# One core, eight pairs of images: GpSimd's combining step six slots later, the first norm's products one in two slots, and the first pair's steps in another order

## The chip, the cores and the metric

The kernel runs on one core of a Trainium2 chip. The metric is the device time of one execution in microseconds; lower is better. Before the change three runs gave a median of 1038.35 us (1036.5 to 1043.99).

## The reference, cut to what matters

The input x has 16 images of 64 channels and 56 x 56 points, all float32. In order:

- a layer norm over the 64 channels of each point; a frequency mask of it that leaves one term, summed over the image; two small matrices and a sigmoid make of that one gate per image and channel; x becomes x + gate * normed
- a second layer norm over the channels of each point, whose result (3136 points per image, 64 wide) is the token that the experts see
- a router (64 to 8) with softmax, of which the two largest weights are kept
- eight experts: gelu(token @ W1 + b1) @ W2 + b2, 64 to 128 to 64, each multiplied by the token's weight for it (zero for six of the eight) and summed onto x

```python
x = x + conv_ref(ln_c(x))          # gate per image and channel
t = tokens(x)
out = t + sum_e we[:, None] * (gelu(ln_t(t) @ w1_e + b1_e) @ w2_e + b2_e)
```

## The kernel before

**Tiling.** Two images stand side by side on the 128 partitions (2 x 64 channels); there are 8 such pairs. A pair's 3136 points are cut into 7 chunks of 448. One *slot* is one expert on one chunk, so a pair takes 56 slots (`BODY`) and the whole 448.

**The body of a slot.** TensorE multiplies the chunk with the expert's first matrix (`z`, line 973), two slots together at each even slot; ScalarE takes the gelu into `g` (L561); TensorE multiplies with the second matrix (`y`, L1115), three slots after `z`, two slots together at each odd slot; VectorE adds the bias and multiplies by the token's weight, which stands copied over the 64 channels in `wb` (`wy`, L720). The products of two experts are summed by GpSimd (L543, experts 0+1 and 2+3 of a chunk), and VectorE adds six sums per chunk onto `x1` (the joins, L801, 7 to 12 slots after the chunk's first slot). `y` has two banks: TensorE may not write the next but one product before VectorE has read this one, so a late VectorE stops TensorE within two slots.

**The preparation of a pair** runs beside the body of the pair before it: load of x; `center1` (TensorE subtracts the channel mean, ScalarE copies and squares, L568 and L573); `var1` (TensorE sums the squares, in two groups of four and three chunks; ScalarE copies the sums to `vr1`); `vstore1`, `vload1` (a DMA to DRAM and one back, which spread the sums over all partitions as `vt1`); `pow1a`, `pow1b` (GpSimd raises them to -1/2, L485, and after the last forms `twice` and `base`); `rstore1`, `repeat1` (DMAs that copy the result over the channels, into `rb`); `norm1` (VectorE, L860, the products with their sums); `total`, `hidden`, `out`, `gate` (the small matrices, L867 to L891); `square2`; `add1` (L873); `var2`, `vstore2`, `vload2` (three sums per point, loaded as `vt2`); `combine` (five short GpSimd operations, L499 to L503) and `pow2a`, `pow2b` (L511), which make the second norm's factor; `rstore2`, `repeat2`; `norm2` (GpSimd, L537); `logits`, `turn_l`, `route0` to `route7` (VectorE mostly), `weights` (GpSimd, L521), `turn_w`, `wstore` and `repeat` (DMAs that fill `wb` for a chunk, L441).

**What sets the order.** `schedule()` gives each step of each pair a slot, and each engine runs through all slots in order, and within a slot through its steps in the order in which its `slot` function lists them. A slot is no time: an engine goes on as soon as the semaphores of its next instruction allow. All DMAs are issued by SyncE's queue (SP), in its own order of the slots. For pairs 2 to 7 a step's slot is `t0` plus a number, with `t0 = 56 r - LEAD`. Pair 1 uses the same numbers with a shift for late ones; pair 0 has a list of its own and its own way (row sums and a Newton iteration on VectorE, `rows1`, `rows2`, `combine_rows`, in place of DMAs and GpSimd), at negative slots. The preparation of pair 1 up to `repeat1` stands there too. Routing of pair 0 has three groups: chunk 0, chunks 1 and 2, chunks 3 to 6.

Within a slot GpSimd's order is: pow1, combine, pow2, weights, norm2, the sum of products (L543). SP's is: store, load, vstore1, vload1, rstore1, repeat1, vstore2, vload2, rstore2, repeat2, wstore, repeat.

Of the kernel before, what the change touches and what calls it, by code (L numbers as in the profile page):

```python
# [14 lines left out]
IMG = 2  # L15
# [26 lines left out]
LEAD = 96  # L42
# [5 lines left out]
SPREAD = 4  # L48

# [10 lines left out]
def schedule():  # L60

    at = {}
    for r in range(1, PAIRS):
        t0 = BODY * r - LEAD
        for k in range(CH):
            at["load", r, k] = t0 + 2 * k
            at["center1", r, k] = t0 + 13 + 2 * k
            at["norm1", r, k] = t0 + 41 + k
            at["add1", r, k] = t0 + 52 + 2 * k
            at["square2", r, k] = t0 + (48 + k if k < 4 else 50 + k)  # L70
            at["norm2", r, k] = t0 + 70 + k
        for name, when in (("total", 48), ("hidden", 49), ("out", 50), ("gate", 51)):
            at[name, r, 0] = t0 + when
        for name, when in (("var1", (20, 26)), ("vstore1", (21, 27)), ("vload1", (24, 29)), ("pow1a", (29, 31)),
# [3 lines left out]
                           ("logits", (74, 79)), ("turn_l", (75, 80)), ("weights", (84, 94)), ("turn_w", (86, 96)),  # L78
                           ("wstore", (87, 97))):
            for i, w in enumerate(when):  # L80
                at[name, r, i] = t0 + w
        for n in range(8):
            at[f"route{n}", r, 0] = t0 + 76 + n
            at[f"route{n}", r, 1] = t0 + 85 + n
# [6 lines left out]
    for name, r, i in list(at):  # L91
        if r == 1 and name not in ("repeat", "store") and at[name, r, i] > BODY - LEAD + 40:
            at[name, r, i] += 4
    at["repeat", 1, 0] += 2


    for k in range(CH):
        at["center1", 0, k] = -100 + k
        at["norm1", 0, k] = -88 + k
        at["square2", 0, k] = -88 + k  # L100
        at["add1", 0, k] = -77
        at["norm2", 0, k] = -71 if k == 0 else -69
    for name, slots in (("rows1", (-93,)), ("spread1", (-89,)), ("total", (-81,)), ("hidden", (-80,)), ("out", (-79,)),
                        ("gate", (-78,)), ("rows2", (-77,)), ("combine_rows", (-76,)), ("fold", (-73,)),
                        ("spread2", (-72,)), ("logits", (-70, -66, 6)), ("turn_l", (-68, -58, 7)),
                        ("turn_ahead", (-65,)), ("weights", (-59, -49, 16)), ("turn_w", (0, 4, 18)),
                        ("spread_w", (1, 1, 3, 3)), ("wstore", (0, 4, 18)), ("repeat", (1, 5, 6, 18, 20)),
# [6 lines left out]
    for name, slots in (("load", (-101,) * 7), ("center1", (-92, -91, -90, -85, -84, -83, -82)), ("var1", (-75, -74)),  # L114
                        ("vstore1", (-75, -74)), ("vload1", (-73, -72)), ("pow1a", (-72, -70)), ("pow1b", (-71, -69)),
                        ("rstore1", (-68, -66)), ("repeat1", (-67, -65))):
# [5 lines left out]
def build(nc, x, se_w1, se_w2, mask, gate_w, gate_b, W1, b1, W2, b2, ident, ident_h, codes, halves, out):  # L122
# [7 lines left out]
    with ExitStack() as ctx:  # L130
# [105 lines left out]
        pool_steps = sem("pool_steps")  # L236
# [85 lines left out]
        def turn_l_bank(r, gi):  # L322

            return cen if (r, gi) == (0, 1) else misc
# [7 lines left out]
        def _(sp):  # L332
            def slot(m):
# [74 lines left out]
                for r, gi in due(m, "wstore"):  # L408
# [10 lines left out]
                    if rest:  # L419
                        sp.dma_start(rows[128 * whole:128 * whole + rest, :], wgt_t[0:rest, whole, :]  # L420
# [42 lines left out]
        def _(pool):  # L463
# [14 lines left out]
            def slot(m):  # L478
# [673 lines left out]
```

## Time and profile before

| what | value |
|---|---|
| median of 3 runs | 1038.35 us |
| the profiled execution: its own time | 1040.4 us |
| its span, first to last instruction | 1038.2 us |
| TensorE busy | 916.6 us, 88% |
| VectorE busy | 664.6 us, 64% |
| ScalarE busy | 550.7 us, 53% |
| GpSimd busy | 390.7 us, 38% |
| DMA, share of 16 engines | 64.7% |
| mean granted TensorE clock | 0.953 of full speed |
| start of the first slot's `z` | 51.9 us |
| length of the body of pair 0, 1, 2, 3 | 154.9, 122.6, 122.9, 123.9 us |
| length of the body of pair 4, 5, 6, 7 (with the end) | 122.4, 122.9, 114.4, 102.4 us |

Times in the views are microseconds from the first instruction. A row of the timeline gives the start, how long the group of instructions took, engine, line, operation, output<-inputs, shapes and count, and in brackets the idle time of the engine just before with what ended it. In the list of waits a row gives who waited for whom: total us, how often, the longest.

### The profile page before, as it was taken

To read this page: it belongs to the slowest core of one execution; us is meant where nothing else is said; L and a number is where in the kernel's file an instruction comes from. 1 tells how busy PE (TensorE), PEld (TensorE's weight loads), DVE (VectorE), ACT (ScalarE), POOL (GpSimd) and SP (SyncE) were. 2 spreads that over 40 slices of the span, in tenths; PEclk is the share of its full clock that TensorE was granted. 3 is DMA by queue.
4 is the path that set the end of the run, shared out by engine and by line. 5 is a ranking of instruction groups with operands and counts; after the bars stand their busy time and mean duration, and the time that the engine had idled before them with its cause. 6 is when DMAs were issued, how large, how long until landed. Compare 5 with 4: busy or idle time off the path is not lost.

```text
span 1038.2 us, 14665 instructions
## 1 busy us (share of the span) xinstructions
PE 916.6 (88%) x4644; PEld 322.3 (31%) x4644; DVE 664.6 (64%) x1300; ACT 550.7 (53%) x729; POOL 390.7 (38%) x348
## 2 busy tenths in 40 slices
PE   7678769899799979999699997999979997999997
PEld 3342223233233323333233332333223332333332
DVE  5548444886477754786448864578547775586666
ACT  4244436465465635656365563655546563455553
POOL 0221073523625255441546245171362525521111
PEclk9888979999899989999899998999989999999999
DMA  6055764497737968188773978459782795848650
GB/s 159 3 133 138 163 155 113 112 227 178 182 75 152 233 166 192 37 190 197 171 179 77 205 176 194 112 122 222 178 186 66 162 221 122 187 101 191 155 121 27
DMA packets 52930, 155.22 MB, mean 150 GB/s; under 512 B 25712, under 2 KB 41592, under 8 KB 45944
## 3 DMA queue, kind: packets, MB, share of 16 engines
q1 hardware_dynamic: 52856, 154.31, 64.7%
q8 instruction: 38, 0.62, 0.3%
q14 instruction: 36, 0.29, 0.1%
HBM read 138.78 MB, written 15.50 MB: 149 GB/s over the span
## 4 chain that ended last, share of the span: by engine, by line
PE 49%; issue 15%; DMA 12%; POOL 10%; DVE 7%; SPq 5%; ACT 2%; DVEq 0%; POOLq 0%; ACTq 0%
PE z L973 20%; PE y L1115 20%; DMA vt<-v_rows 8%; DMA v_rows<-vr 4%; POOL r L485 4%; POOL wy L543 3%; SPq L384 3%; DVE wy L720 3%; PE cen L1102 2%; POOL r L511 1%; DVE x L801 1%; SPq L441 1%; PE misc L1048 1%; DVE xs L860 1%; PE misc L938 1%
## 5 line engine op out<-in xcount | busy, mean ns | idle before, releaser
L561 ACT ACTIVATE g<-z,b1t 128x896 f32<-128x896 f32 x448 | 434.8, 1004 | 377.7 <-PE z L973 377.7
L720 DVE SCALAR_TENSOR_TENSOR wy<-y,b2t,wb 128x448 f32<-128x448 f32 x448 | 304.1, 680 | 271.7 <-PE y L1115 269.2
L1115 PE MATMUL y<-g,w 128*64 128x448 f32 x1792 | 397.6, 561 | 67.1 <-DVE wy L720 66.7
L973 PE MATMUL z<-xs,w1c 64*128 64x448 f32 x1792 | 409.9, 577 | 0.0
L543 POOL TENSOR_TENSOR wy<-wy 128x448 f32<-128x448 f32 x112 | 149.5, 1335 | 381.7 <-DVE wy L720 381.7
L801 DVE TENSOR_TENSOR x<-x,wy 128x448 f32<-128x448 f32 x336 | 212.1, 631 | 74.2 <-POOL wy L543 74.0
L973 PEld LDWEIGHTS z<-xs,w1c 64*128 64x128 f32 x1792 | 158.2, 191 | 248.8 <-issue 172.9
L1115 PEld LDWEIGHTS y<-g,w 128*64 128x64 f32 x1792 | 111.7, 138 | 301.7 <-issue 169.0
L485 POOL TENSOR_TENSOR r<-vt,neg_half 128x14 f32<-128x14 f32 (+2 forms) x28 | 75.0, 2687 | 51.8 <-DMA vt<-v_rows 51.8
L511 POOL TENSOR_TENSOR r<-vt,neg_half 128x14 f32<-128x14 f32 (+2 forms) x28 | 65.6, 2351 | 1.1
L537 POOL TENSOR_TENSOR xs<-x,rb 128x448 f32<-128x448 f32 x49 | 60.0, 1253 | 0.6 <-DMA rb<-r_rows 0.6
L499 POOL TENSOR_TENSOR cross<-vt,twice 128x28 f32<-128x28 f32 (+1 forms) x14 | 4.9, 348 | 113.0 <-DMA vt<-v_rows 113.0
L521 POOL TENSOR_TENSOR wgt<-wsel,z_rec 112x128 f32<-112x128 f32 (+2 forms) x32 | 14.2, 469 | 83.5 <-DVE wsel L786 83.5
L1102 PE MATMUL cen<-x,cmat 128*64 128x448 f32 x176 | 43.8, 577 | 0.0
L873 DVE SCALAR_TENSOR_TENSOR x<-xs,gate,x 128x448 f32<-128x448 f32 x56 | 43.7, 789 | 0.0
L860 DVE SCALAR_TENSOR_TENSOR xs<-xs,rb 128x448 f32<-128x448 f32 x49 | 35.8, 731 | 0.0
L568 ACT ACTIVATE xs<-cen 128x448 f32<-128x448 f32 x43 | 23.4, 544 | 11.2 <-PE cen L1102 11.0
L590 ACT ACTIVATE sq<-xs 128x448 f32<-128x448 f32 x49 | 28.0, 571 | 0.0
L750 DVE RECIPROCAL rden<-th 112x256 f32<-112x256 f32 (+3 forms) x17 | 24.8, 1461 | 0.1
L573 ACT ACTIVATE sq<-cen 128x448 f32<-128x448 f32 x43 | 23.5, 547 | 0.0
L633 ACT ACTIVATE ex<-rden,neg_one 112x256 f32<-112x256 f32 (+3 forms) x17 | 8.0, 471 | 23.6 <-DVE rden L750 23.4
L1010 PE MATMUL misc<-sq,scol 128*32 128x448 f32 x98 | 13.4, 549 | 6.2 <-issue 6.1
(138 smaller groups left out, 362.0 us busy)
## 6 DMA issues: line engine op xcount, KB each, us to landing
wb<-w_rows SPq DMA_DIRECT2D x108, 896.0 KB, 10.5
x<-in_x_dram SPq DMA_DIRECT2D x56, 224.0 KB, 5.7
rb<-r_rows SPq DMA_DIRECT2D x28, 448.0 KB, 6.1
out_dram<-x SPq DMA_DIRECT2D x56, 224.0 KB, 10.4
rb<-r_rows SPq DMA_DIRECT2D x28, 336.0 KB, 4.8
wb<-w_rows SPq DMA_DIRECT2D x12, 224.0 KB, 4.6
v_rows<-vr SPq DMA_DIRECT2D x56, 7.0 KB
v_rows<-vr SPq DMA_DIRECT2D x56, 5.2 KB
```

The costliest lines, as they stand in the source:

```text
L485: nc.gpsimd.tensor_tensor(r1[:, c0:c0 + n], vt1[:, c0:c0 + n], neg_half[:, 0:n], ALU.pow).then_inc(r1_ready, 1)
L511: nc.gpsimd.tensor_tensor(r2[:, gi, c0:c0 + n], vt2[:, gi, 0, c0:c0 + n], neg_half[:, 0:n], ALU.pow).then_inc(r2_ready, 1)
L537: nc.gpsimd.tensor_tensor(xs[:, r % XBUF, k, :], x1[:, r % XBUF, k, :], rb[:, k * N:(k + 1) * N], ALU.mult).then_inc(xs_ready, 1)
L543: nc.gpsimd.tensor_tensor(wy[:, e, :], wy[:, e, :], wy[:, e - 1, :], ALU.add).then_inc(paired, 1)
L561: nc.scalar.activation(g[:, m % GBUF, :, :], z[:, m % 2, :, 0:N], ACT.Gelu, bias=b1t[:, e:e + 1]).then_inc(gelu_done, 1)
L720: nc.vector.scalar_tensor_tensor(out=wy[:, e, :], in0=y[:, e % 2, 0:N], scalar=b2t[:, e:e + 1], in1=wb[:, j % WBUF, e, :], op0=ALU.add, op ...
L801: nc.vector.tensor_tensor(x1[:, r % XBUF, k, :], x1[:, r % XBUF, k, :], wy[:, e, :], ALU.add).then_inc(added, 1)
L860: nc.vector.scalar_tensor_tensor(out=xs[:, r % XBUF, k, :], in0=xs[:, r % XBUF, k, :], scalar=1.0, in1=scales, op0=ALU.mult, op1=ALU.mult, ...
L873: nc.vector.scalar_tensor_tensor(out=x1[:, r % XBUF, k, :], in0=xs[:, r % XBUF, k, :], scalar=gate[:, 0:1], in1=x1[:, r % XBUF, k, :], op0 ...
L973: last = nc.tensor.matmul(z[:, s % 2, i, 0:N], w1c[part, e, :], xs[part, r % XBUF, k, :], start=True, stop=True)
L1102: last = nc.tensor.matmul(center1_bank(r, k)[part], cmat[:, part], x1[:, r % XBUF, k, :], start=True, stop=True)
L1115: last = nc.tensor.matmul(y[i * C:(i + 1) * C, s % 2, 0:N], w2[:, e, :], g[:, s % GBUF, i, :], start=True, stop=True)
```

## The change

`LEAD` goes from 96 to 106, so `t0` is ten slots earlier, and the numbers of the steps behind the first norm grow. In slots relative to 56 r this puts, for pairs 2 to 7: load to repeat1 10 earlier; norm1 from one per slot at -55 to -49 to one in two slots at -65 to -53; total to vload2 4 earlier; combine and pow2 2 later (so six slots more lie between vload2 and combine: 7 in place of 1); rstore2 and repeat2 1 to 2 later; norm2, logits, routing, weights, turn_w, wstore 1 later. Relative to the pair in work this moves pow1 of the next pair to slots -21 to -18, among norm2 (-25 to -19), and norm1 of the next pair to -9 to +3, among the routing of the second group (-10 to -3).

For pair 1 norm1 stands at slots 3 to 9 (before 5 to 11), total to var2 2 earlier, combine 4 later (26 and 30), norm2 and all behind it 3 later, the first fill of `wb` at slot 54 (before 51).

For pair 0: the row sums of the first norm are taken chunk by chunk as each square is ready; one row product is formed earlier; three row steps wait for two of three sums; gate times normed is formed by ScalarE (into `wy`) and added by GpSimd, where VectorE did both; ScalarE's copies and squares for chunks 3 to 6 of pair 1 come behind (`take1`); norm2 of chunks 3 to 6 is interleaved with the routing of chunk 0; the routing of chunks 1 and 2 comes into slots 0 to 3 and its logits into a bank of `y`.

```diff
-LEAD = 96
+LEAD = 106
+SECOND_LATER = 6
...
-            at["norm1", r, k] = t0 + 41 + k
-            at["add1", r, k] = t0 + 52 + 2 * k
-            at["square2", r, k] = t0 + (48 + k if k < 4 else 50 + k)
-            at["norm2", r, k] = t0 + 70 + k
-        for name, when in (("total", 48), ("hidden", 49), ("out", 50), ("gate", 51)):
+            at["norm1", r, k] = t0 + 41 + 2 * k
+            at["add1", r, k] = t0 + 58 + 2 * k
+            at["square2", r, k] = t0 + (54 + k if k < 4 else 56 + k)
+            at["norm2", r, k] = t0 + 81 + k
+        for name, when in (("total", 54), ("hidden", 55), ("out", 56), ("gate", 57)):
...
-                           ("var2", (53, 57)), ("vstore2", (54, 58)), ("vload2", (57, 61)), ("combine", (58, 62)),
-                           ("pow2a", (59, 63)), ("pow2b", (60, 64)), ("rstore2", (63, 66)), ("repeat2", (64, 67)),
-                           ("logits", (74, 79)), ("turn_l", (75, 80)), ("weights", (84, 94)), ("turn_w", (86, 96)),
-                           ("wstore", (87, 97))):
+                           ("var2", (59, 63)), ("vstore2", (60, 64)), ("vload2", (63, 67)), ("combine", (70, 74)),
+                           ("pow2a", (71, 75)), ("pow2b", (72, 76)), ("rstore2", (74, 78)), ("repeat2", (75, 79)),
+                           ("logits", (85, 90)), ("turn_l", (86, 91)), ("weights", (95, 105)), ("turn_w", (97, 107)),
+                           ("wstore", (98, 108))):
...
-        if r == 1 and name not in ("repeat", "store") and at[name, r, i] > BODY - LEAD + 40:
-            at[name, r, i] += 4
-    at["repeat", 1, 0] += 2
+        if r == 1 and name not in ("repeat", "store", "norm1") and at[name, r, i] > BODY - LEAD + 40:
+            at[name, r, i] += SECOND_LATER
     for k in range(CH):
+        at["norm1", 1, k] = 3 + k
+    for k in range(RING):
+        at["repeat", 1, k] = max(at["repeat", 1, k], at["wstore", 1, 0])
...
+                        ("spread2", (-82,)), ("norm2", (-81, -79, -79, -76, -74, -68, -68)),
+                        ("logits", (-80, -76, 6)), ("turn_l", (-78, 0, 7)),
+                        ("turn_ahead", (-73,)), ("weights", (-69, 3, 16)), ("turn_w", (1, 4, 18)),
+                        ("spread_w", (1, 1, 5, 5)), ("wstore", (1, 4, 18)), ("repeat", (2, 5, 6, 18, 20)),
+                        ("route0", (-77, 1, 8)), ("route1", (-76, 1, 9)), ("route2", (-75, 1, 10)),
...
+    for k in range(3, CH):
+        at["take1", 1, k] = -86
...
+                for r, k in due(m, "add1"):
+                    if r == 0:
+                        pool.wait_ge(gated, k + 1)
+                        nc.gpsimd.tensor_tensor(x1[:, 0, k, :], x1[:, 0, k, :], wy[:, k, :], ALU.add).then_inc(x1_ready, 1)
...
+                for r, _ in due(m, "rows2"):
+                    act.wait_ge(gate_ready, 1)
+                    for k in range(CH):
+                        if k == 4:
+                            act.wait_ge(rows2_psum, 3)
+                            nc.scalar.activation(u_row, cen[:, 0:HALF], ACT.Square).then_inc(mean_squared, 1)
+                        nc.scalar.activation(wy[:, k, :], xs[:, 0, k, :], ACT.Copy, scale=gate[:, 0:1]
+                                             ).then_inc(gated, 1)
+                for r, k in due(m, "center1") + due(m, "take1"):
+                    if r == 1 and k >= 3 and not due(m, "take1"):
+                        continue
...
-            def sum_rows(bank, window, source):
+            def sum_rows(bank, window, source, ready=None):
                 for k in range(CH):
+                    if ready is not None:
+                        pe.wait_ge(ready, k + 1)
...
-                    pe.wait_ge(sq1_ready, CH)
-                    sum_rows(misc[:, 0:HALF], hsel, square_of).then_inc(rows1_psum, 1)
+                    sum_rows(misc[:, 0:HALF], hsel, square_of, sq1_ready).then_inc(rows1_psum, 1)
```

## Rows read from the trace of the kernel before

**Rows 1.** The list of waits: who waited for whom, total us, times, longest.
```profile
POOL cross L499 <- DMA vt<-v_rows: 113.0, 13, 20.5
PE y L1115 <- DVE wy L720: 66.7, 16, 14.5
```

**Rows 2.** Timeline of GpSimd at the second combine of one pair.
```profile
752.45 0.23 POOL L499 TENSOR_TENSOR cross<-vt,twice 128x21 f32<-128x21 f32 x1 [7.30 <-DMA vt<-v_rows]
...
756.07 1.13 POOL L543 TENSOR_TENSOR wy<-wy 128x448 f32<-128x448 f32 x1
```

**Rows 3.** Chain of waits, 725 to 765 us: start, us, what.
```profile
740.18 0.49 SPq L441
...
742.44 9.94 DMA vt<-v_rows
```

**Rows 4.** Timeline of TensorE behind the second combine, two pairs.
```profile
138.76 1.76 PE L1115 MATMUL y<-g,w 128*64 128x448 f32 x4 [14.51 <-DVE wy L720]
140.45 3.36 PE L973 MATMUL z<-xs,w1c 64*128 64x448 f32 x8
...
635.64 1.76 PE L1115 MATMUL y<-g,w 128*64 128x448 f32 x4 [6.54 <-DVE wy L720]
637.33 3.12 PE L973 MATMUL z<-xs,w1c 64*128 64x448 f32 x8
640.38 0.97 PE L1102 MATMUL cen<-x,cmat 128*64 128x448 f32 x4
```

**Rows 5.** Timeline of TensorE: its pace where it waits for nothing.
```profile
952.95 1.77 PE L973 MATMUL z<-xs,w1c 64*128 64x448 f32 x8
...
956.31 1.77 PE L973 MATMUL z<-xs,w1c 64*128 64x448 f32 x8
```

**Rows 6.** Windows: length, busy PE, PEld, DVE, ACT, POOL; granted clock; DMA share, GB/s.
```profile
124.00:146.80 22.80, 8.29 (x26) 2.43 (x24) 5.81 (x10) 3.54 (x5) 13.85 (x16) 0.63 0.59 146
...
698.60:821.50 122.90, 111.32 (x552) 38.20 (x550) 80.26 (x156) 68.58 (x91) 53.34 (x46) 0.97 0.71 162
```

**Rows 7.** Timeline of TensorE: its smaller stops.
```profile
92.16 0.19 PE L1021 MATMUL misc<-ydc,sew1b 128*8 128x1 f32 x2 [4.63 <-DVE ydc L869]
92.28 3.26 PE L1115 MATMUL y<-g,w 128*64 128x448 f32 x8
...
196.62 0.60 PE L1071 MATMUL misc<-idf,wgt 112*128 112x112 f32 x2 [2.43 <-POOL wgt L521]
197.16 3.00 PE L1115 MATMUL y<-g,w 128*64 128x448 f32 x8
...
690.72 0.97 PE L1115 MATMUL y<-g,w 128*64 128x448 f32 x4 [1.49 <-DVE wy L720]
...
715.28 0.19 PE L1021 MATMUL misc<-ydc,sew1b 128*8 128x1 f32 x2 [1.15 <-DVE ydc L869]
```

**Rows 8.** Timeline of GpSimd: the pows of pow1, norm2, and pows alone.
```profile
45.67 9.14 POOL L485 TENSOR_TENSOR r<-vt,neg_half 128x14 f32<-128x14 f32 x4 [44.65 <-DMA vt<-v_rows]
...
644.83 6.29 POOL L537 TENSOR_TENSOR xs<-x,rb 128x448 f32<-128x448 f32 x5
...
677.93 2.97 POOL L485 TENSOR_TENSOR r<-vt,neg_half 128x14 f32<-128x14 f32 x1
...
682.04 6.27 POOL L485 TENSOR_TENSOR r<-vt,neg_half 128x14 f32<-128x14 f32 x2
```

**Rows 9.** DMA issues: what, count, KB each, median us from issue to landing.
```profile
wb<-w_rows SPq DMA_DIRECT2D x108, 896.0 KB, 10.5
...
rb<-r_rows SPq DMA_DIRECT2D x28, 336.0 KB, 4.8
...
w_rows<-wgt_t SPq DMA_DIRECT2D x8, 112.0 KB, 1.8
```

**Rows 10.** Timelines of ScalarE and of TensorE in the start.
```profile
28.81 0.23 ACT L616 ACTIVATE gth<-misc 128x1 f32<-128x1 f32 x1
...
30.17 6.05 PE L938 MATMUL misc<-g,wb 128*32 128x224 f32 x56 [3.50 <-DVE wb L891]
```

More of the change, by code:

```diff
@@ L103, in schedule @@
[L103 to L107, printed above, removed]
[3 rows of a table removed]
+        at["norm1", 1, k] = 3 + k
@@ new lines, in schedule @@
+    for k in range(RING):
+        at["repeat", 1, k] = max(at["repeat", 1, k], at["wstore", 1, 0])
+    for k in range(CH):
+        at["center1", 0, k] = -110 + k
+        at["norm1", 0, k] = -98 + k
+        at["square2", 0, k] = -98 + k
+        at["add1", 0, k] = -87
+    for name, slots in (("rows1", (-103,)), ("spread1", (-99,)), ("total", (-91,)), ("hidden", (-90,)), ("out", (-89,)),
+                        ("gate", (-88,)), ("rows2", (-87,)), ("combine_rows", (-86,)), ("fold", (-83,)),
+                        ("spread2", (-82,)), ("norm2", (-81, -79, -79, -76, -74, -68, -68)),
+                        ("logits", (-80, -76, 6)), ("turn_l", (-78, 0, 7)),
+                        ("turn_ahead", (-73,)), ("weights", (-69, 3, 16)), ("turn_w", (1, 4, 18)),
+                        ("spread_w", (1, 1, 5, 5)), ("wstore", (1, 4, 18)), ("repeat", (2, 5, 6, 18, 20)),
[3 rows of a table added]
@@ L111, in schedule @@
         for i, slot in enumerate(slots):
             at[name, 0, i] = slot
-    for name, slots in (("load", (-101,) * 7), ("center1", (-92, -91, -90, -85, -84, -83, -82)), ("var1", (-75, -74)),
-                        ("vstore1", (-75, -74)), ("vload1", (-73, -72)), ("pow1a", (-72, -70)), ("pow1b", (-71, -69)),
-                        ("rstore1", (-68, -66)), ("repeat1", (-67, -65))):
+    for k in range(3, CH):
+        at["take1", 1, k] = -86
+    for name, slots in (("load", (-111,) * 7), ("center1", (-102, -101, -100, -95, -94, -93, -92)), ("var1", (-85, -84)),
+                        ("vstore1", (-85, -84)), ("vload1", (-83, -82)), ("pow1a", (-82, -80)), ("pow1b", (-81, -79)),
+                        ("rstore1", (-78, -76)), ("repeat1", (-77, -75))):
@@ L419, in slot @@
                     if rest:
-                        sp.dma_start(rows[128 * whole:128 * whole + rest, :], wgt_t[0:rest, whole, :]
+                        sp.dma_start(rows[128 * whole:128 * whole + rest, :], wgt_t[0:rest, last_part(r, gi), :]
                                      ).then_inc(w_stored[gi], 16)
@@ L562, in slot @@
                                          ).then_inc(gelu_done, 1)
-                for r, k in due(m, "center1"):
+                for r, _ in due(m, "rows2"):
+                    act.wait_ge(gate_ready, 1)
+                    for k in range(CH):
+                        if k == 4:
[6 more added lines that the diff above has]
+                        continue
                     if r:
@@ L604, in slot @@
                     nc.scalar.activation(vr2[0:32 * n, gi, :], misc[0:32 * n, 0:N], ACT.Copy).then_inc(v2_ready, 1)
-                for r, _ in due(m, "rows2"):
-                    act.wait_ge(rows2_psum, 3)
-                    nc.scalar.activation(u_row, cen[:, 0:HALF], ACT.Square).then_inc(row_steps, 1)
                 for r, _ in due(m, "fold"):
@@ L651, in slot @@
                     if rest:
-                        last = nc.scalar.activation(wgt_t[0:rest, whole, :],
+                        last = nc.scalar.activation(wgt_t[0:rest, last_part(r, gi), :],
                                                     misc[0:rest, whole * P:(whole + 1) * P], ACT.Copy)
@@ L1088, in slot @@
                                                     idf[0:IMG * NE * T, row:row + 1].to_broadcast([IMG * NE * T, C]),
-                                                    wgt_t[0:IMG * NE * T, 0, :], start=True, stop=True)
+                                                    wgt_t[0:IMG * NE * T, 1, :], start=True, stop=True)
                     last.then_inc(w_spread_psum, 1)
```

44 lines of the change are left out of this document (23 added, 21 removed), and 5 rows, old and new, of the table t0.

## The prediction

> **What bounds the kernel now.** I read the table of shares first: TensorE is busy 88% of the span, so the question is what fills the other 12%. Where nothing stops it, TensorE starts the next two slots 3.36 us after the last two [rows 5]; 56 slots at that pace are 94 us, and a body in the middle takes 122.9 [rows 6]. Of the rest, some 15 to 17 us are the next pair's matmuls, which stay. TensorE is busy 111.3 of 122.9, so about 11.6 us per pair are stops.
>
> The list of waits names them: TensorE waited 66.7 us for VectorE's `wy`, 16 times, and GpSimd waited 113.0 us at L499 for `vt2` [rows 1]. The two belong together. GpSimd stands 7.30 us at the head of the second combine, and the sum of products that a join needs comes behind it, at 756.07 [rows 2]. The chain shows why `vt2` is late: its load, issued at 742.44, took 9.94 us because it stands in SP's queue behind a fill of `wb` issued at 740.18 [rows 3]. Each stop is followed by a second cost: `z` takes 3.12 or 3.36 us for two slots in place of 1.77 [rows 4, 5]. The stretch around the longest stop has a mean granted clock of 0.63, the whole body of a middle pair 0.97 [rows 6]: behind a stop TensorE runs on the lower of its two levels (1.2 and 2.4 GHz) at first.
>
> **The change part by part.** The sum is made against the profiled execution (1040.4 us, span 1038.2), which is 2 us above the median of the three runs.
>
> *1. Combine six slots later.* I count from the end of TensorE's `var2` of a group. For group 1 a fill of `wb` is now issued ahead of `vload2`, so `vt2` lands at about 16: 4.5 until SP has issued the six stores and the fill, 10.5 for the fill [rows 9], and the small load right behind. GpSimd, which has only product sums to do before, is there at 12, waits 4, does combine and the first pow, and has the next product sum done 7 us before the join needs it. For group 2 `vload2` stands ahead of the next fill and lands at about 12, while GpSimd comes at 19. So neither stops a join. Of the 66.7 us of TensorE's waits [rows 1] nine short ones are not this: five of 1.49 like the one at 690.72 [rows 7], and four of about 0.5 to 0.8, 10 together. That leaves 57. The low clock behind each adds 1.35 for six and 1.6 for the first [rows 4, 5]: 10. **Gain 67**; bounds 45 (one stop in three left) and 67.
>
> *2. The first norm's products one in two slots.* VectorE was too late with `total`: TensorE stopped 1.15 us at 715.28, and 4.63 at 92.16 in pair 0, where the next `y` then took 3.26 [rows 7] instead of 1.7, half of 3.36. I leave 0.3 of each 1.15, and 1 us in pair 0 (routing of chunks 3 to 6 still lies in those slots). Gain 0.85 x 6 + 5.2, **10**; bounds 5 and 13.
>
> *3. The same products now meet routing.* Norm1 at slots -9 to -3 falls on the routing of group 2 (-10 to -3). VectorE needs about 1.0 us per slot for `wy` and joins, some 0.6 for norm1, and up to 1.3 for one routing step, against 1.68; its backlog reaches 2 us, of which the two `y` banks hide about 1.8. **Cost 0.6 x 5, 3**; bounds 0 and 10.
>
> *4. Pow1 of the next pair among norm2 of this one.* This is the new place to look at. Time zero is the end of `var1` group 1 on TensorE (slot -30). SP: the stores of `vr1` are issued by 1.9, then rstore2 and a fill of `wb` at 2.4, of which the second half, issued at 3.0, lands at 13.5 [rows 9]; then `rb` of group 2 (336 KB), 3.5 more; then `vload1`. A small load behind a fill lands with it [rows 3], so `vt1` lands at about 17. GpSimd is there at 12.5, so it stands 4.5 us. Then come a pow of 2.97, two of 6.27 together, and three norm2 of 6.29/5 each [rows 8]: chunk 6 of norm2 is done at 30.0, the next product sum at 31.3. TensorE wants chunk 6 for the second logits at slot -16: seven pairs of slots less the parts done, with two centrings of 0.8, one `var1` and one logits of 0.9 and the transposes, 28.4. It waits 1.6. The join then starts 31.4, ahead of a long routing step; I add 1.4 for that. **Cost 3 per pair in the five pairs that have a next one: 15.** The old stop of 1.49 at this work (pow1 behind `weights`) goes: 5 x 1.49 = 7.5. Net cost 7.5. Bounds: no stop at all, if `vt1` comes 4.5 us earlier and the pows take the 9.14 us for four that they take alone [rows 8] (gain 7.5), and 7 us per pair (net cost 27).
>
> What the trace shows here is a queue in which a small load lands just behind the large ones ahead of it [rows 3]. The Trainium skill ("DMA: Bandwidth & Descriptors", Queues, rings and completion order) says that completion is not first in, first out per issuing engine: a later small transfer may finish before an earlier large one. By that rule `vt1` could land near 7, this stop would not exist and the sum would be 15 us lower; by the row it does.
>
> *5. Pair 0's body.* Three changes. The stop of 2.43 for GpSimd's `weights` of pair 1 and the low clock behind it (3.00 for 1.7) [rows 7] go, since pow1 no longer stands next to it: gain 3.7. Pair 1's norm2 now comes at slots 37 to 43 behind pair 2's pows at 35 to 37, whose second `vt1` waits in the queue behind `rb` of 448 KB: counted as in 4, chunk 3 of norm2 ends 15.9 us after TensorE begins slot 36, and TensorE wants it for the first logits at 8.4. Cost 7.5 and 1.5 of low clock. And `wb` for pair 1's first chunk is stored at slot 54 and needed at 59: 10.9 us of TensorE's pace, against 0.6 for the copy, 1.8 for the store and 11 for the fill [rows 9], 3 late. Net **cost 8.3**; bounds a gain of 3.7 and a cost of 20.
>
> *6. The start.* The row sums taken chunk by chunk save about 1.3. The gate's tanh stands at 28.81 behind the squares and copies of pair 1 on ScalarE; with those behind it, it comes 2 us earlier, and TensorE, which idled 3.50 us ahead of the next sums [rows 10], starts 3.3 earlier. But those copies (`take1`) now stand ahead of `var1` and of the folded weights on ScalarE, and the fold closes the chain: I find the second spread 0 to 2.5 us earlier. The gate's products on ScalarE and GpSimd replace 4.2 us of VectorE that lay beside TensorE's sums: nothing on the path; GpSimd's seven adds end some 5 us before norm2 wants them, and were that gone they would cost it. Interleaving norm2 with routing makes up little, because `wgt_t` still stands behind the second routing's square on ScalarE. **Gain 1**; bounds -2 and 4. The reordered row steps, the banks and part numbers cost nothing beyond this: each takes another free bank or place.
>
> Sum: 67 + 10 - 3 - 7.5 - 8.3 + 1 = **59**. 1040.4 - 59 = 981, and 2 less for the median: 979.
>
> **The rivals.**
> *A, clean.* Terms 4 and 5 cost nothing, because `vt1` overtakes the fill or the pows take their time alone: 15 and 9 us less, about 955. For it: pows alone take 9.14 for four. Against: the load of 742.44 [rows 3].
> *B, the stop moves.* GpSimd's wait at pow1 is as dear as the one at combine was: `vt1` later by 8 to 9 us, because its rows are themselves stored behind a fill. From 12.5 on (when GpSimd is there) up to about 15.4 it is free, behind that each us costs one in five pairs and some in pair 0: 59 - 5 x 9 - 8, about 1032. Against: those stores are issued ahead of the fill.
> *C, slower.* VectorE stops for `rb` at norm1's first chunk. That step moved ten slots earlier, while `repeat1`, which fills `rb`, may only start when norm2 chunk 6 has read it, which is later. I find `rb` landed 36 us after time zero, and VectorE there at 42 plus the stop of term 4. Each us over that margin of 8 stops `wy` and so TensorE, in six pairs. If rstore1 and repeat1 both land behind a fill of 10.5 us [rows 9], 20 are lost: 12 over, with the low clock 14, x 6 = 84, less 59: about 1064. It turns the sign from 10 us per pair over the margin. Against: only one fill is issued in that stretch.
> *D, the change does not free combine:* then only terms 2 to 6 act, about 1046; against it, the 20 against 12 us of term 1.
>
> **How the numbers follow.** Forecast 0.70 (own range 960 to 1005), A 0.15, B 0.06, C 0.04, D 0.02, between forecast and B 0.03. A measurement of this kernel can tell about 1% from no change. Faster by over 1% are the forecast, A and the part between: 0.88; within 1% B and D: 0.07; slower C and a part of the unknown: 0.05. The range of 8 in 10 takes in A and leaves out B, C and D: 950 to 1008.
>
> **What would show it.** Term 1: GpSimd's wait at L499 in the first group only, some 5 us, and no wait of a join for L543 behind it. Term 2: TensorE's waits for `ydc` gone from the list. Term 4: GpSimd waits at L485 for `vt`, and TensorE stops of 1 to 4 us at L1048 or L1115 near slot -16. Term 5: one stop at L1048 of some 7 us near slot 41 of pair 0, and `wy` waiting for `wb` at slot 59. C: VectorE waits at L860 for `rb`. The forecast is wrong if bodies 1 to 5 are not at 112 to 118 us, or if pair 0's body keeps a stop of over 10 us.

## The result: 4.1% faster, 997 us, where 979 was forecast

The changed kernel takes 997.05 us (median of 4 runs, 994.73 to 999.37), the kernel before on the same chip 1039.41 (1036.5 to 1043.99): a ratio of 0.9589, 95% interval 0.9546 to 0.9631. That is 42 us where the forecast had 59. The profiled execution of after takes 997.3 us, with a span of 995.5, against 1040.4 and 1038.2; the mean granted clock rises from 0.953 to 0.973.

The list of waits of the changed kernel; its first row answers to the second of [rows 1], its second to the first (z is now L1000, y L1142, `wy` L741, the sums of products L557, pow1 L499, combine L513):

```profile
PE y L1142 <- DVE wy L741: 13.9, 30, 0.9
POOL cross L513 <- DMA vt<-v_rows: 24.9, 8, 4.4
POOL r L499 <- DMA vt<-v_rows: 40.8, 8, 7.1
PE misc L1047 <- DVE ydc L892: 16.2, 7, 5.5
PE misc L1074 <- POOL xs L551: 12.0, 5, 8.4
```

The long stops of y are gone: 66.7 us in 16 waits have become 13.9 in 30, none over 0.9. GpSimd waits for `vt` at combine in the first group (2.8 to 4.4 us), only once and for 0.62 in the second, and no join waits behind it. Its timeline at the two combines of one pair, which answers to [rows 2]; the second stands without a wait:

```profile
823.30 0.25 POOL L513 TENSOR_TENSOR cross<-vt,twice 128x28 f32<-128x28 f32 x1 [3.22 <-DMA vt<-v_rows]
...
834.48 0.68 POOL L513 TENSOR_TENSOR cross<-vt,twice 128x21 f32<-128x21 f32 x1
```

The last three rows of the list are what has become the limit. The timeline of TensorE in the same profile shows where it stops now:

```profile
163.44 1.72 PE L1074 MATMUL misc<-xs,gw 128*32 128x448 f32 x8 [8.43 <-POOL xs L551]
165.09 2.74 PE L1142 MATMUL y<-g,w 128*64 128x448 f32 x8
...
211.54 0.19 PE L1047 MATMUL misc<-ydc,sew1b 128*8 128x1 f32 x2 [5.54 <-DVE ydc L892]
211.67 3.25 PE L1142 MATMUL y<-g,w 128*64 128x448 f32 x8
...
755.48 0.95 PE L1074 MATMUL misc<-xs,gw 128*32 128x448 f32 x6 [1.82 <-POOL xs L551]
...
757.54 3.16 PE L1142 MATMUL y<-g,w 128*64 128x448 f32 x8
...
775.17 1.77 PE L1000 MATMUL z<-xs,w1c 64*128 64x448 f32 x8
...
782.49 0.97 PE L1142 MATMUL y<-g,w 128*64 128x448 f32 x4 [0.69 <-DVE wy L741]
...
787.36 1.77 PE L1000 MATMUL z<-xs,w1c 64*128 64x448 f32 x8
...
797.89 0.19 PE L1047 MATMUL misc<-ydc,sew1b 128*8 128x1 f32 x2 [1.70 <-DVE ydc L892]
```

These are, in order: the first logits of pair 1 in pair 0's body; the stop for `ydc` behind the first products of pair 1, where VectorE stands for the weight rows `wb` (its own row is below); the second logits of a middle pair (the longest of these: in bodies 1 to 5 the stop is none, 0.29, 0.29, 1.13 and 1.82); the slots where norm1 meets the routing (12.19 us for six slots from 775.17 to 787.36, where the pace of [rows 5] gives 10.08); and the stop for `ydc`. VectorE at the first products of pair 1:

```profile
207.24 0.68 DVE L741 SCALAR_TENSOR_TENSOR wy<-y,b2t,wb 128x448 f32<-128x448 f32 x1 [2.78 <-DMA wb<-w_rows]
```

The bodies, from one pair's first `z` to the next, and the start ahead of the first:

| kernel | start | body 0 | 1 | 2 | 3 | 4 | 5 | 6 | 7 |
|---|---|---|---|---|---|---|---|---|---|
| before | 51.9 | 154.9 | 122.6 | 122.9 | 123.9 | 122.4 | 122.9 | 114.4 | 102.4 |
| after | 57.1 | 138.9 | 123.5 | 116.4 | 116.4 | 117.2 | 117.9 | 105.8 | 102.4 |
| after, another execution (e14) | 51.9 | 138.6 | 124.3 | 116.0 | 118.0 | 116.2 | 117.6 | 105.8 | 102.4 |

### The profile page after: what moved, and what is told of

Its sections match the earlier page's. It is cut to its first block, busy times and chain, and to the rows that moved or that the text cites. A ratio compares the mean times of both kernels' runs of the same rounds, so it can differ in the third digit from the quotient of the medians.

```text
span 995.5 us, 14668 instructions
## 1 busy us (share of the span) xinstructions
PE 912.6 (92%) x4644; PEld 319.5 (32%) x4644; DVE 672.1 (68%) x1293; ACT 552.3 (55%) x736; POOL 391.8 (39%) x355
## 4 chain that ended last, share of the span: by engine, by line
PE 39%; POOL 20%; issue 18%; DVE 13%; DMA 8%; ACT 1%; SPq 1%; POOLq 0%; DVEq 0%; ACTq 0%
PE y L1142 16%; PE z L1000 16%; DMA vt<-v_rows 6%; POOL r L525 5%; DVE wy L741 4%; POOL xs L551 4%; POOL r L499 4%; POOL wy L557 4%; DVE x L822 3%; DVE xs L883 1%; DMA wb<-w_rows 1%; PE z L1128 1%; POOL twice L504 1%; PE misc L1036 1%; PE misc L1074 1%
## 5 line engine op out<-in xcount | busy, mean ns | idle before, releaser
L741 DVE SCALAR_TENSOR_TENSOR wy<-y,b2t,wb 128x448 f32<-128x448 f32 x448 | 303.5, 680 | 260.8 <-PE y L1142 255.3
L1142 PE MATMUL y<-g,w 128*64 128x448 f32 x1792 | 396.5, 558 | 14.2 <-DVE wy L741 13.9
L1000 PE MATMUL z<-xs,w1c 64*128 64x448 f32 x1792 | 402.3, 567 | 2.4 <-ACT g L575 2.4
L557 POOL TENSOR_TENSOR wy<-wy 128x448 f32<-128x448 f32 x112 | 143.0, 1279 | 398.8 <-DVE wy L741 398.0
L1000 PEld LDWEIGHTS z<-xs,w1c 64*128 64x128 f32 x1792 | 155.4, 187 | 245.2 <-issue 184.4
L822 DVE TENSOR_TENSOR x<-x,wy 128x448 f32<-128x448 f32 x336 | 212.9, 634 | 20.2 <-POOL wy L557 20.0
L1142 PEld LDWEIGHTS y<-g,w 128*64 128x64 f32 x1792 | 110.4, 137 | 249.0 <-issue 160.7
L499 POOL TENSOR_TENSOR r<-vt,neg_half 128x14 f32<-128x14 f32 (+2 forms) x28 | 66.3, 2374 | 40.8 <-DMA vt<-v_rows 40.8
L525 POOL TENSOR_TENSOR r<-vt,neg_half 128x14 f32<-128x14 f32 (+2 forms) x28 | 70.1, 2513 | 1.1
L551 POOL TENSOR_TENSOR xs<-x,rb 128x448 f32<-128x448 f32 x49 | 57.5, 1189 | 6.5 <-DMA rb<-r_rows 6.5
L535 POOL TENSOR_TENSOR wgt<-wsel,z_rec 112x128 f32<-112x128 f32 (+2 forms) x32 | 16.7, 546 | 83.0 <-DVE wsel L807 83.0
L883 DVE SCALAR_TENSOR_TENSOR xs<-xs,rb 128x448 f32<-128x448 f32 x49 | 30.1, 615 | 0.0
L1074 PE MATMUL misc<-xs,gw 128*32 128x448 f32 x112 | 17.0, 578 | 12.3 <-POOL xs L551 12.0
L643 ACT ACTIVATE lrow<-misc 128x448 f32<-128x448 f32 (+3 forms) x17 | 9.2, 542 | 22.8 <-PE misc L1074 22.8
```

The source lines that it names most:

```text
L499: nc.gpsimd.tensor_tensor(r1[:, c0:c0 + n], vt1[:, c0:c0 + n], neg_half[:, 0:n], ALU.pow).then_inc(r1_ready, 1)
L525: nc.gpsimd.tensor_tensor(r2[:, gi, c0:c0 + n], vt2[:, gi, 0, c0:c0 + n], neg_half[:, 0:n], ALU.pow).then_inc(r2_ready, 1)
L551: nc.gpsimd.tensor_tensor(xs[:, r % XBUF, k, :], x1[:, r % XBUF, k, :], rb[:, k * N:(k + 1) * N], ALU.mult).then_inc(xs_ready, 1)
L557: nc.gpsimd.tensor_tensor(wy[:, e, :], wy[:, e, :], wy[:, e - 1, :], ALU.add).then_inc(paired, 1)
L741: nc.vector.scalar_tensor_tensor(out=wy[:, e, :], in0=y[:, e % 2, 0:N], scalar=b2t[:, e:e + 1], in1=wb[:, j % WBUF, e, :], op0=ALU.add, op ...
L822: nc.vector.tensor_tensor(x1[:, r % XBUF, k, :], x1[:, r % XBUF, k, :], wy[:, e, :], ALU.add).then_inc(added, 1)
```

## The experiments

The start took 52 to 58 us in executions of the same instructions (last part of this section), so the table has it by itself; "rest" is the span less the start, and what the edits did is read from it. All but e12 are edits of the changed kernel. In e5 and e8 lines from L97 on, in e2 lines from L1014 on, count one more than in after; in e9 and e13 lines from L97 on count six more, from L1014 on seven.

| kernel | median | ratio to before, interval | start | rest |
|---|---|---|---|---|
| before | 1039 | 1 | 51.9 | 986.3 |
| after / the same again, e14 | 997.1 / 993.7 | 0.9589 (0.9546 to 0.9631) / 0.957 (0.9542 to 0.9598) | 57.1 / 51.9 | 938.4 / 938.8 |
| e1: combine six slots earlier again | 1028.7 | 0.989 (0.9849 to 0.9931) | 57.9 | 975.9 |
| e12: before, fills two slots later | 1012.9 | 0.9753 (0.972 to 0.9785) | 52.2 | 959.6 |
| e15: e1, fills two slots later | 1013.2 | 0.9759 (0.9729 to 0.9788) | 53.6 | 955.8 |
| e10: norm1 one a slot | 1004.6 | 0.9674 (0.9648 to 0.9701) | 53.7 | 946.2 |
| e5: norm1 and its sum two slots earlier | 981.8 | 0.9444 (0.9406 to 0.9481) | 52.5 | 928.5 |
| e7: pow1 four slots later | 983.1 | 0.9439 (0.9403 to 0.9475) | 51.9 | 926.9 |
| e6: pair 1's late steps 3 later, not 6 | 992.8 | 0.9549 (0.9513 to 0.9585) | 52.4 | 936.8 |
| e8: e5 and e7 | 971.1 | 0.9356 (0.9317 to 0.9394) | 51.7 | 914.2 |
| e9: e8, pair 0's order, rows1 whole | 962.0 | 0.9267 (0.9244 to 0.929) | 52.9 | 907.1 |
| e13: e9, fills two slots later | 965.5 | 0.9307 (0.9275 to 0.9339) | 53.1 | 909.7 |
| e2: rows1 whole | 996.0 | 0.9605 (0.9572 to 0.9638) | 54.4 | 938.7 |

### What freed the combine: e1, e12, e15, e13

```diff
# e1
-("combine", (70, 74)), ("pow2a", (71, 75)), ("pow2b", (72, 76))
+("combine", (64, 68)), ("pow2a", (65, 69)), ("pow2b", (66, 70))
```

> The changed kernel with one part undone: the combine and the second pow of both groups stand six slots earlier again, right behind the load of the sums as they did before; norm1, norm2, the order of pair 0 and the longer lead stay as changed. Theory (the combine's place is what freed GpSimd): the combine again waits 4 to 8 us for its sums (`POOL cross <- DMA vt`), the join behind it comes late, TensorE's y waits for VectorE's joins grow from 13.9 us back to 45 to 67, with the low clock behind each stop; bodies 1 to 5 go from 116-118 back to 124 or more; time 1035 to 1050. Rival (the earlier loads and the longer lead freed it, and the place of the combine matters little): GpSimd's wait stays at the two of 3 to 4 us that the changed kernel shows, the time is 995 to 1010.

Measured: the rest is 37 us longer, so the combine's place carries most of the gain. But y waits only 35.3 us for joins, not 45 to 67, and the time is 6 us under the lower end of the theory. The rest of the 66.7 had gone by something else in the change. The list of waits of e1, and its timeline of GpSimd at one pair's two combines:

```profile
POOL cross L513 <- DMA vt<-v_rows: 74.5, 7, 19.6
PE y L1142 <- DVE wy L741: 35.3, 37, 6.0
```
```profile
736.61 0.24 POOL L513 TENSOR_TENSOR cross<-vt,twice 128x28 f32<-128x28 f32 x1 [9.53 <-DMA vt<-v_rows]
...
744.41 0.23 POOL L513 TENSOR_TENSOR cross<-vt,twice 128x21 f32<-128x21 f32 x1
```

In the kernel before GpSimd stood at both, 7.30 us at the second [rows 2]; here it stands only at the first. The longer lead has moved the loads four slots against the fills of `wb`, which stay where they are. So the fill that stood ahead of the second group's load [rows 3] now stands ahead of the first's. I tested that by moving the fills instead:

```diff
# e12, on the kernel before; e15, on e1; e13, on e9
-at["repeat", r, k] = BODY * r + NE * k + (-12 if k else -7)
+at["repeat", r, k] = BODY * r + NE * k + (-10 if k else -7)
```

> The kernel before, with one number changed: the weight rows of chunks 1 to 6 are fetched (wb <- w_rows) 10 slots ahead of their use instead of 12. The combine and all else stand as before the change. In the kernel before, the fill of 740.18 us is issued ahead of the load of the second group's sums (742.44) and that load lands behind it, 9.94 us later; in e1_combine_back, whose lead is four slots longer, the fill goes ahead of the first group's load instead (10.0 us), the second group's takes 3.2 us, and y waits for joins 35.3 us instead of 66.7. Theory (the fill on the queue ahead of the sums makes the stop, and its slot against the sums' loads is worth as much as the combine's own slot): the second group's load now goes out ahead of its fill and lands in 2 to 4 us; GpSimd's waits for vt fall from 113 us below 60, y's waits for joins from 66.7 to 20 to 40, time 1000 to 1022. Rival (the sums are late by themselves, by their stores and loads, and only a later combine helps): the waits stay above 90 and 55 us, time 1030 to 1042.

> e1_combine_back (the changed kernel with the combine six slots earlier again) with the weight rows fetched 10 slots ahead instead of 12, as in e12_before_fills. Theory (what made the combine stop was the fill ahead of its sums' load; with the fills out of the way six slots more bring nothing): the first group's load now goes out one slot ahead of its fill, GpSimd's waits for vt fall from 74.5 us below 45, y's waits for joins from 35.3 below 22, time 998 to 1012. Rival (the sums need the six slots whatever stands on the queue, since store and load alone take longer than one slot): GpSimd's waits stay above 60, y's above 30, time 1020 to 1030.

The chain of waits, start, length and what: of e12 (first fence) with its next combine, and of e15 with the fill ahead of it:

```profile
712.62 10.24 DMA vt<-v_rows
722.92 0.63 POOL cross L499
...
731.14 0.20 POOL cross L499
```
```profile
707.87 0.48 SPq L451
...
709.72 12.02 DMA vt<-v_rows
721.74 0.07 issue
721.80 0.24 POOL cross L513
```

One number in the kernel before is worth 25 us (ratio 0.9753), within what the theory gave. The waits miss it: 93.5 us at combine and 44.9 for y, because the fill now stands ahead of the first group's load (10.24 us) in place of the second's. In e15 it is the reverse, the second group's load takes 12.02, and the waits are 80.5 and 30.5: half of e1's loss comes back (17 of 37 us of the rest remain). The waits are the rival's (above 60 and 30), the time lies between the two theories. So the loads of the two groups, four slots apart, meet fills eight slots apart whose landing takes 10.5 us [rows 9], about six slots at the pace of [rows 5]. At four settings (the loads 0, 2, 4 and 6 slots earlier against the fills than before the change: before, e12, e1, e15) at least one group's load lands behind a fill; the phase decides which one and whether a join stands behind it. With the combine six slots later the wait is harmless in the two phases that were tried, that of after and e9 and that of e13:

> e9_pair0_order with the same number changed: weight rows fetched 10 slots ahead instead of 12. Theory (with the combine six slots later no PE wait is left that the fills cause in the steady pairs, so their slot is worth nothing there): bodies 2 to 5 within 1 us of 112.7, time 959 to 965. Rival (the rows come two slots later and VectorE waits for wb): stops of 1 to 3 us at the first product of a chunk, six a pair; time 970 or more.

In e13 the second group's load takes 11.84 us in body 5, much as in e15, yet GpSimd waits only 2.5 us in all at combine (28.9 in e9), and the bodies 2 to 5 are 112.7 to 113.2 as in e9 (112.7). At 965.5, half a microsecond above the theory's range, it is no faster than e9. The rival's waits of VectorE for `wb` do not come; VectorE waits 7.5 us for `rb`, 3.5 in e9.

### Norm1: e10, e5

```diff
# e10
-at["norm1", r, k] = t0 + 41 + 2 * k
+at["norm1", r, k] = t0 + 41 + k
# e5
-at["norm1", r, k] = t0 + 41 + 2 * k
+at["norm1", r, k] = t0 + 39 + 2 * k
-for name, when in (("total", 54), ("hidden", 55), ...
+for name, when in (("total", 52), ("hidden", 55), ...
+at["total", 1, 0] = 10
```

> The changed kernel with norm1's products one a slot again from pair 2 on, as before the change, and all else (its sum at slot 54 too) as changed. Theory of the prediction (norm1 one a slot makes VectorE late for the joins; one in two slots is worth some 10 us): y's waits for VectorE's joins grow by 1 to 2 us a pair, time 1002 to 1010. Rival (the distance from the sum to the hidden layer set the ydc stop in both kernels and the density is worth nothing): the 1.70 us ydc stop stays as it is, time within 3 us of 997; or shorter by up to 6 where the routing then meets fewer products.

> The changed kernel with norm1's products two slots earlier (the same one in two slots) and the routing sum that ends them at slot 52 instead of 54, so that it stands three slots ahead of the hidden layer and not one; pair 1's keeps its place. Theory (the stop of 1.70 us on ydc is set by the distance of one slot from the sum to the hidden layer, not by how dense norm1 stands): the 1.70 us stops in pairs 1 to 6 go, and with them some of the low clock behind them: 8 to 10 us faster than the changed kernel, 987 to 990. Rival (VectorE is behind because norm1 and the routing meet, so the sum comes late wherever it stands): the stop stays above 1 us, or the small waits of y for the join, now 0.33 to 0.69 us, grow by as much; time 995 to 1000.

One product a slot costs 8 us in the rest, 3 of them in body 1, where VectorE waits 5.1 us for `wb` (2.8 in after). y's waits grow from 13.9 to 20.7, as expected. The stop for `ydc` is not what it costs: in bodies 2 to 6 it falls to 1.16, the size before the change, and only in body 1, behind `wb`, it grows, from 5.54 to 7.33. So the rival's unchanged 1.70 does not show either. In e5 the stop is gone: 2.4 us in 2 waits are left, pair 0's and one of 0.2, and the rest is 10 us shorter. Timelines of VectorE and GpSimd show what makes it. First after, VectorE (first fence) and GpSimd (second) in the same stretch; the third fence is VectorE in e5, the fourth VectorE in e10 and the fifth TensorE there:

```profile
796.66 0.15 DVE L890 TENSOR_REDUCE stot<-ssum 128x1 f32<-128x7 f32 x1
796.85 0.90 DVE L892 TENSOR_TENSOR ydc<-stot,dc 128x1 f32<-128x1 f32 x1
```
```profile
796.29 1.44 POOL L557 TENSOR_TENSOR wy<-wy 128x448 f32<-128x448 f32 x1 [8.67 <-DVE wy L741]
```
```profile
780.55 0.15 DVE L891 TENSOR_REDUCE stot<-ssum 128x1 f32<-128x7 f32 x1
780.73 0.16 DVE L893 TENSOR_TENSOR ydc<-stot,dc 128x1 f32<-128x1 f32 x1
```
```profile
801.04 0.15 DVE L890 TENSOR_REDUCE stot<-ssum 128x1 f32<-128x7 f32 x1
801.23 0.90 DVE L892 TENSOR_TENSOR ydc<-stot,dc 128x1 f32<-128x1 f32 x1
```
```profile
802.28 0.19 PE L1047 MATMUL misc<-ydc,sew1b 128*8 128x1 f32 x2 [1.16 <-DVE ydc L892]
```

`ydc` is one element per partition. It takes 0.16 us in e5 and 0.90 in after, where it ends with GpSimd's sum (796.29 + 1.44 = 797.73). In after, e14, e7 and e10 all 24 `ydc` of pairs 1 to 6 lie beside that sum and take 0.90; in before and e5 none does and all take 0.16. So two things make the 1.70: the sum starts at 796.66, when TensorE (free at 796.19) already waits, and the product is held 0.74 more. In e10, where the last product stands seven slots ahead of the sum and not one, the sum starts before TensorE is free (801.04 and 801.12), and of the 1.16 the hold alone is 0.74.

### Pow1: e7, and both: e8

```diff
# e7
-("pow1a", (29, 31)), ("pow1b", (30, 32))
+("pow1a", (33, 35)), ("pow1b", (34, 36))
```

> The changed kernel with the first norm's two pow steps four slots later, behind norm2's products instead of among them. Theory (the pow that stands among norm2 waits for its sums, `POOL r <- DMA vt`, 40.8 us in 8 waits, and passes 1.8 to 2 us a pair on to the logits): the waits of the logits for xs and the low clock behind them go, five pairs gain 2 to 3.5 us each, time 980 to 988. Rival (the pow's result is loaded back as rb for the first products of norm1, and comes too late): VectorE waits for rb at norm1's first product, y stops for the joins behind it by 2 us or more a pair; time 997 to 1012.

> The two moves e5_norm1_early and e7_pow1_later together. Theory (the ydc stop and the logits' stop are two separate stops at different slots, and what hides neither hides the other): their gains add up, 8 to 10 us from the first and 10 to 12 from the second against the changed kernel; bodies 2 to 5 at 112 to 114; time 972 to 979. Rival (they share a chain: the pow four slots later and norm1 two slots earlier pinch the transfer of rb between them): VectorE waits for rb at norm1's first product by 1 to 3 us a pair and y stops for the join behind it; time 980 to 988.

In e7 one wait of the logits is left (6.3 us, pair 0's), GpSimd waits for `vt` at pow1 once (7.1, ahead of the first slot) and instead 43.0 us for `rb` at norm2, where in the steady pairs TensorE does not wait for it. The rest is 12 us shorter; bodies 2 to 5 are 114.5 each, 1.5 to 3.5 less than in after and e14. VectorE does not wait for `rb`. In e8 the two gains add up (24 us of the rest; 10 and 12 alone), bodies 2 to 5 are at 112.7, and of the rival 2.5 us of VectorE's waits for `rb` appear.

### Pair 0 and 1: e6, e9

```diff
# e6
-            at[name, r, i] += SECOND_LATER
+            at[name, r, i] += SECOND_LATER if name == "add1" or at[name, r, i] < BODY - LEAD + 69 else 3
# e9, beside e8's edits and e2's
+    at["pow1a", 2, 0] = 35
+    at["pow1b", 2, 0] = 36
+    for n, slot in enumerate((43, 43, 44, 45, 46, 47, 48, 48)):
+        at[f"route{n}", 1, 0] = slot
+    at["weights", 1, 0], at["turn_w", 1, 0], at["wstore", 1, 0] = 49, 51, 52
```

> The changed kernel with pair 1's steps behind its second load of sums (combine, second pow, norm2, logits, routing, weights, first chunks' loads) shifted by three slots instead of six. Theory (pair 0's body of 138.9 us holds two stops that this shift of six slots makes: 8.4 us of the logits for norm2's chunks and about 7 us of the first products of pair 1 for their weight rows): both shrink, pairs 0 and 1 together are 10 to 15 us shorter, time 982 to 987. Rival (three slots less put the combine back on top of its sums): GpSimd waits 3 to 6 us for vt in pair 0, a join comes late and a y stop of the same size takes the place; time 995 to 1002.

> e8_norm1_pow1 with three more moves. In pair 0: the first of pair 2's two pow steps stands ahead of pair 1's norm2 again (slots 35 and 36; GpSimd was idle there in e7_pow1_later, from 134.9 to 144.2 us, with the sums landed at 137.2), and the routing of pair 1's first group is packed so that its weights are stored two slots earlier. At the start: rows1 waits for all seven squares again. Theory for pair 0 (8.4 us of the logits come from pow steps of GpSimd between norm2's chunks, 5.5 us at the first products of pair 1 from a weight row fetched two slots late): the first stop falls below 4 us, the second below 1.5 us, pairs 0 and 1 together are 8 to 12 us shorter than in e8. Rival (both wait for the chain of the second norm's sums, rb landing at 148 to 150 us, whatever stands on GpSimd): together under 4 us shorter. For the start, theory (the squares' sums taken chunk by chunk leave TensorE so sparse that its clock falls): the granted clock stays at 1.00 from 20 to 28 us and pair 0's first product starts at 52; rival (it falls whatever the order): 0.5 to 0.6 and 57.

e6 was half wrong. The second stop falls to 1.35 us, but the logits' stop is 9.46, not less: GpSimd now waits 8.70 for `vt` in pair 0 (the rival's wait) and norm2's chunk 3 comes only about 1 us earlier, so the earlier logits only wait longer. Bodies 0 and 1 are 2.9 us shorter together, not 10 to 15. What holds norm2's chunks up was in e7's trace: after `rb` had landed, two pows stood between chunks 1 and 3. In e9 these stand ahead of norm2. Its timeline of TensorE at the two places, and at the new stop behind the second logits:

```profile
152.95 0.96 PE L1081 MATMUL misc<-xs,gw 128*32 128x448 f32 x8 [2.19 <-POOL xs L557]
...
167.46 0.54 PE L1095 MATMUL misc<-idf,lrow 96*112 96x96 f32 x4 [1.64 <-ACT lrow L649]
...
170.34 1.76 PE L1149 MATMUL y<-g,w 128*64 128x448 f32 x4 [1.45 <-DVE wy L747]
...
197.89 0.20 PE L1054 MATMUL misc<-ydc,sew1b 128*8 128x1 f32 x2
```

8.43 has become 2.19 and 5.54 nothing; 3.1 come back behind the second logits. Bodies 0 and 1 are 249.8 together, 7.1 less than in e8 (256.9), just under the 8 to 12 expected. At 962.0 us e9 is the fastest kernel here, 3.4% under after by the ratios (0.9267 / 0.9589).

### The start: e2, e14

```diff
# e2
-sum_rows(misc[:, 0:HALF], hsel, square_of, sq1_ready).then_inc(rows1_psum, 1)
+pe.wait_ge(sq1_ready, CH)
+sum_rows(misc[:, 0:HALF], hsel, square_of).then_inc(rows1_psum, 1)
```

> The changed kernel with rows1 waiting for all seven squares again, as before the change; the rest as changed. Theory (taken chunk by chunk, the sums leave TensorE sparse ahead of its 2.2 us wait for VectorE, and its clock falls at 20 us: so in the profiles of the changed kernel and of e1_combine_back, where pair 0's first product starts at 57 and 58 us, though not in those of e5, e6 and e7 with 52): rows1 ends 0.3 to 1 us later, the granted clock stays at 1.00 from 20 to 28 us, the first product starts at 52 to 53. Rival (rows1 ends later and the clock falls as well, or it is the landing of the inputs that decides): 57 to 58. The time follows the start: 992 to 998.

> The changed kernel itself, unaltered, for its start: the same instructions up to pair 0's first product took 57.1 and 57.9 us in the profiles of the changed kernel and e1_combine_back, with TensorE's granted clock at 0.5 from 20 to 26 us, and 51.9 to 52.5 us in those of e5, e6 and e7 with the clock at 1.00. Theory (the start takes either course from one execution to the next, by when the inputs land): TensorE goes on behind the wait for VectorE near 20 us; before 19.9 the clock stays at 1.00 and the start is 52, behind 20.0 it falls and the start is 54 to 58. Rival (this program always falls): 57, whatever the landing. Time 993 to 1000 either way.

Windows of after (first fence) and of e14 (second), the same program, with the columns of [rows 6]: the granted clock is the number behind the five engines. Below them TensorE's timeline at pair 1's centring, of after and of e14:

```profile
20.00:23.00 3.00, 2.85 (x53) 2.64 (x56) 1.75 (x7) 0.59 (x2) 0.00 (x0) 0.57 0.40 42
23.00:26.00 3.00, 3.00 (x18) 0.84 (x10) 2.97 (x14) 3.00 (x6) 0.00 (x0) 0.50 0.00 0
```
```profile
20.00:23.00 3.00, 3.00 (x50) 1.78 (x34) 2.65 (x9) 1.99 (x4) 0.00 (x0) 1.00 0.26 18
23.00:26.00 3.00, 2.37 (x14) 0.84 (x10) 1.86 (x11) 2.01 (x5) 0.00 (x0) 1.00 0.00 0
```
```profile
23.63 4.99 PE L1128 MATMUL z<-x,cmat 128*64 128x448 f32 x16
```
```profile
21.61 3.23 PE L1128 MATMUL z<-x,cmat 128*64 128x448 f32 x16
```

The theory of e2 fell: with rows1 whole the clock went down all the same (0.62 from 23 to 26 us, first product at 54.4), in e12 as well, whose start has the instructions of the kernel before (0.62 too, yet the first product at 52.2), and in e9 and e13, also whole, it did not. Of e14's theory the first half held: the same program that started at 57.1 started at 51.9. That the landing of the inputs decides is not shown. With rows1 chunk by chunk the five executions in which TensorE went on behind its wait at 19.2 to 19.7 us kept the full clock, the four at 20.1 to 20.7 lost it and started at 53.6 to 57.9. With rows1 whole the order is the other way (lost at 20.0 in two, kept at 20.2, 20.6 and 20.7). What decides it is left open.

## Why the prediction was right and wrong, step by step

**1, combine: held.** The long stops of y are gone, and GpSimd waits in the first group, 2.8 to 4.4 us where about 4 was worked out. The size was a little low: before, the four slots around the stop took from 748.44 to 765.66, 17.2 us, in place of 3.36 + 4.1 (two more slots with one centring of 0.8), and much the same in each body: some 75 in all for 67. Two rows of TensorE's timeline, kernel before:

```profile
748.44 1.77 PE L973 MATMUL z<-xs,w1c 64*128 64x448 f32 x8
...
765.66 1.77 PE L973 MATMUL z<-xs,w1c 64*128 64x448 f32 x8
```

What the term was put down to was only half right: e1 and e12 show that the lead's four slots against the fills carry part of it. D does not hold: the long stops of y are gone, and in e1 they are partly back. Loads of sums issued behind a fill took 9.98, 10.24 and 12.02 us and landed with it, as in [rows 3]. In none of these traces did such a load land ahead of the fill (185 loads). So A's condition is not met. The Trainium skill's rule behind A ("DMA: Bandwidth & Descriptors", Queues, rings and completion order: completion is not first in, first out per issuing engine) does not show in these loads.

**2, norm1 one in two slots: failed, 10 forecast, about 0 found.** The stop of 1.15 was put down to the density of the products, and was to shrink to 0.3. It grew to 1.70 in five pairs (2.8 us lost; the sixth is part of the 5.54 under 5). Pair 0's fell from 4.63 to 2.15, though pair 1's products stand one a slot as before. What the step had wrong is what the stop hangs on. In both kernels the last product stands one slot ahead of the sum, and the sum one slot ahead of the hidden layer. With three slots behind the sum the stop is gone (e5). With the last product seven slots ahead of the sum it is 1.16 (e10), of which GpSimd's sum beside `ydc` makes 0.74. The density is worth 8 us (e10), but only where the change itself put norm1, beside the routing.

**3, norm1 meets routing: right mechanism, too small.** 3 forecast; the six slots from 775.17 on (in the result's timeline) take 2.1 us more, in five pairs 10.5. The bound was 10.

**4, pow1 among norm2: held in its size.** Forecast 15 and, for the old stop, 7.5 back; e7 gives 12 for its removal. GpSimd stands 5.0 to 6.7 us at pow1 in bodies 1 to 5 (4.5 worked out). In the body shown the stop at the logits is 1.82 (1.6 worked out) and y behind it takes 3.16, 1.4 over 1.7, at a granted clock of 0.53. The prediction's 1.4 was for something else, a late join ahead of a long routing step. That is what the other bodies pay: in bodies 1 to 4 the stop is none to 1.13, and the two slots behind it take 4.9 to 5.0 us, where e7 has 3.5. VectorE there, in body 2:

```profile
404.98 0.62 DVE L822 TENSOR_TENSOR x<-x,wy 128x448 f32<-128x448 f32 x1 [2.73 <-POOL wy L557]
...
406.12 1.74 DVE L771 RECIPROCAL rden<-th 112x256 f32<-112x256 f32 x1
```

**5, pair 0: first part held, last part too small.** 7.5 and 1.5 forecast for the logits; 8.43 and 1.0 found. For `wb` of pair 1's first chunk 3 were forecast. VectorE does wait 2.78 for it, but the stop of TensorE behind it, with `ydc`, is 5.54, and the low clock 1.5 more.

**6, the start: failed in the profiled execution, -5.2 for +1.** In e14 it is 0. The step took the clock for that of the kernel before, and did not ask what it does when it falls there. Of the step's parts only the row sums were tried by themselves (e2).

With these, 59 + 8 - 10 - 7.5 + 3 - 4.5 - 6 = 42, against 43.1 between the two profiled executions. The steps that gave too little miss by 28 us together; that the total misses by 17 only is because steps 1 and 4 came out 11 better than forecast, and that is luck. Rival B is refuted (stops at pow1's place of 1.8 at most, not of 8 to 9 us), C too: VectorE's list of waits has no wait for `rb` at norm1. Bodies 2 to 5 lie within the 112 to 118 that was named; body 1, at 123.5 with the late `wb`, does not, and the waits for `ydc` are not gone: two of the prediction's own signs speak against it.

## What to carry over

When a wait is freed by moving the step that waits, ask also what else has moved against it: here a small load stands behind large fills at a fixed beat, and shifting the fills by two slots was worth 25 us by itself. A result that TensorE must have is better given some slots of distance: here three in place of one won 10 us. A step that waits for a transfer (pow1) did better behind the work that others wait for (norm2) than in its midst.

## What the runs showed of the hardware

A VectorE product of one element per partition took 0.90 us in place of 0.16 whenever it fell beside a GpSimd sum of two SBUF inputs (all 48 cases of these traces, and none of the 64 others), and ended with it. GpSimd's sum took 1.44 there and 1.13 in [rows 2], but that is not the small product's doing: in e5 a sum beside a join, with no `ydc` near, took 1.46 (at 782.99). The Trainium skill ("SBUF — State Buffer", SBUF: two separate sides) says that a VectorE operation with two SBUF inputs and a GpSimd operation that reads SBUF share a port pair as an exclusive lock, which the first to start holds for its whole instruction. The 48 cases agree, down to the end: the small product waits for the rest of the large one.

A load of sums of a few columns, issued on SyncE's queue while a fill of 896 KB was out, landed behind the fill each time (185 loads), after 9.31 us in the body of after shown above and 12.02 in e15. With no fill out it took 1.5 to 4.7 us (207 loads, median 1.8).

The start of one and the same program took 51.9 or 57.1 us, with TensorE's granted clock at its higher level (2.4 GHz) or near the lower one (1.2 GHz; 0.50 to 0.57) from 20 to 26 us, while its 16 centring products took 3.23 or 4.99 us.
